# A second spiking layer with one PSUM sum, its carry on GpSimd, and the own tile's tail on both partition halves

## The diff under test

- Second layer: each block of 128 hidden units now takes two matmuls of 192 columns (high and low part of W2) that accumulate into the same 192 columns of PSUM.
- The carry is `v2 + b2`, added on GpSimd after the step before, and no longer `0.5 * v2 + half_b2` on VectorE. VectorE then has three instructions per step: `u2 = 0.5 * carry2 + PSUM`, the new potential, the result.
- Own tile: a third transpose (channels 64 to 191) precedes the tail's, so that the tail lies on both partition halves. The copies out of PSUM become one instruction, as do the two that make the high part, and the low part of the tail is computed from the same partitions that it is written to.

```diff
-                    last = nc.tensor.matmul(lif_ps[:, 0:2 * C], spikes[:, m, n, :],
-                                            w2_parts[:, m, :, :].rearrange("p a c -> p (a c)"), start=m == 0,
-                                            stop=m == M - 1)
+                    for part in range(2):
+                        last = nc.tensor.matmul(lif_ps[:, 0:C], spikes[:, m, n, :], w2_parts[:, m, part, :],
+                                                start=m == 0 and part == 0, stop=m == M - 1 and part == 1)
...
                 nc.tensor.transpose(misc_ps[:, 0:P], x1[:, 0, 0:P], ident[:])
+                nc.tensor.transpose(misc_ps[:, P:2 * P], x1[:, 0, C - P:C], ident[:])
                 nc.tensor.transpose(misc_ps[0:TAIL, P:2 * P], x1[:, 0, P:C], ident[:]).then_inc(x1T_written, 1)
...
-                nc.scalar.activation(x1T_main[q % T_RING][:, n, :], misc_ps[:, 0:P], ACT.Identity)
-                nc.scalar.activation(x1T_tail[q % T_RING][:, n, :], misc_ps[0:TAIL, P:2 * P], ACT.Identity).then_inc(x1T_ready, 1)
+                nc.scalar.activation(x1T[q % T_RING][:, :, P * n:P * n + P],
+                                     misc_ps[:, 0:2 * P].rearrange("p (g q) -> p g q", g=2),
+                                     ACT.Identity).then_inc(x1T_ready, 1)
...
-                nc.scalar.activation(x1n_hi[:, 0:P * count], main, ACT.Identity)
-                nc.scalar.activation(x1n_tail[0:TAIL, 0:P * count], tail, ACT.Identity).then_inc(hi_ready, 1)
+                nc.scalar.activation(x1n[:, :, 0:P * count], x1T[q % T_RING][:, :, 0:P * count],
+                                     ACT.Identity).then_inc(hi_ready, 1)
...
-                nc.vector.tensor_tensor(x1n_lo[:, cols], main, x1n_hi[:, cols].bitcast(F32), ALU.subtract)
-                nc.vector.tensor_tensor(x1n_tail[TAIL:P, cols], tail, x1n_tail[0:TAIL, cols].bitcast(F32),
-                                        ALU.subtract).then_inc(lo_ready, 1)
+                nc.vector.tensor_tensor(x1n_lo[:, cols], values[:, 0, cols], x1n[:, 0, cols].bitcast(F32), ALU.subtract)
+                nc.vector.tensor_tensor(x1n[TAIL:P, 1, cols], values[TAIL:P, 1, cols],
+                                        x1n[TAIL:P, 1, cols].bitcast(F32), ALU.subtract).then_inc(lo_ready, 1)
...
-                land("carry2", nc.vector.scalar_tensor_tensor(carry2[:], v2[:], 0.5, half_b2[:], ALU.mult, ALU.add))
...
-                land("low sum", nc.vector.tensor_tensor(carry2[:], lif_ps[:, C:2 * C], carry2[:], ALU.add))
...
-                nc.vector.tensor_tensor(u2[:], lif_ps[:, 0:C], carry2[:], ALU.add).then_inc(y_read, 1)
...
+                nc.vector.scalar_tensor_tensor(u2[:], carry2[:], 0.5, lif_ps[:, 0:C], ALU.mult, ALU.add)\
+                    .then_inc(y_read, 1)
...
+                nc.gpsimd.tensor_tensor(carry2[:], v2[:], b2_rows[:], ALU.add).then_inc(carry2_ready, 1)
...
+                second_carries(i, range(0, 4))
                 if 0 <= i - 2 < T:
                     inverse_root2(i - 2)
                 if 0 <= i < T:
                     mix(i)
+                second_carries(i, range(4, SLOTS))
```

More of the change, by code:

```diff
@@ L141, in spiking_moe_kernel @@
         w2_parts = sb("w2_parts", [P, M, 2, C], F32R)
-        half_b2 = sb("half_b2", [P, C])
+        b2_rows = sb("b2_rows", [P, C])
         xT = [sb(f"xT{r}", [CUT + 1, 2, S]) for r in range(COL_RING)]
@@ L182, in spiking_moe_kernel @@
         own_x1 = sb("own_x1", [P, OWN_RING, C])
-        x1T_main = [sb(f"x1T_main{r}", [P, LONGEST, P]) for r in range(T_RING)]
-        x1T_tail = [sb(f"x1T_tail{r}", [TAIL, LONGEST, P]) for r in range(T_RING)]
-        x1n_hi = sb("x1n_hi", [P, LONGEST * P], F32R)
+        x1T = [sb(f"x1T{r}", [P, 2, LONGEST * P]) for r in range(T_RING)]
+        x1n = sb("x1n", [P, 2, LONGEST * P], F32R)
         x1n_lo = sb("x1n_lo", [P, LONGEST * P], F32R)
-        x1n_tail = sb("x1n_tail", [P, LONGEST * P], F32R)
         u1 = sb("u1", [P, M, LONGEST, P])
@@ L262, in spiking_moe_kernel @@
         y_read = sem("y_read")
+        v2_ready = sem("v2_ready")
+        carry2_ready = sem("carry2_ready")
         result_ready = sem("result_ready")
@@ L304, in _ @@
                 (half_b1[:], b1.rearrange("(m p) -> p m", p=P)),
-                (half_b2[:], b2.rearrange("(a c) -> a c", a=1).to_broadcast([P, C])),
+                (b2_rows[:], b2.rearrange("(a c) -> a c", a=1).to_broadcast([P, C])),
             ):
@@ L415, in lif1 @@
                 tokens = slice(0, P * count)
-                hi, lo, tail = x1n_hi[:, tokens], x1n_lo[:, tokens], x1n_tail[:, tokens]
+                hi, lo, tail = x1n[:, 0, tokens], x1n_lo[:, tokens], x1n[:, 1, tokens]
                 terms = ((w1_hi, hi), (w1_lo, hi), (w1_hi, lo), (w1_tail_hi, tail), (w1_tail_lo, tail))
@@ L489, in weights_high @@
                     nc.scalar.activation(half_b1[:], half_b1[:], ACT.Identity, scale=0.5)
-                    nc.scalar.activation(half_b2[:], half_b2[:], ACT.Identity, scale=0.5)
                     nc.scalar.activation(w2_raw, w2_raw, ACT.Identity, scale=0.5).then_inc(halved, 1)
@@ L547, in normalize_own @@
                 act.wait_ge(rstd2_ready, t + 1)
[L548 to L551, removed]
+                for g in range(2):
+                    values = x1T[q % T_RING][:, g, P * n:P * n + P]
+                    last = nc.scalar.activation(values, values, ACT.Identity,
+                                                bias=shift2[:, g:g + 1], scale=rstd2[:, g:g + 1])
                 last.then_inc(normed, 1)
@@ L558, in high @@
                 act.wait_ge(lif1_done, units_before[q])
-                main = x1T_main[q % T_RING][:, 0:count, :].rearrange("p n q -> p (n q)")
-                tail = x1T_tail[q % T_RING][:, 0:count, :].rearrange("p n q -> p (n q)")
-                nc.scalar.activation(x1n_hi[:, 0:P * count], main, ACT.Identity)
-                nc.scalar.activation(x1n_tail[0:TAIL, 0:P * count], tail, ACT.Identity).then_inc(hi_ready, 1)
+                nc.scalar.activation(x1n[:, :, 0:P * count], x1T[q % T_RING][:, :, 0:P * count],
+                                     ACT.Identity).then_inc(hi_ready, 1)
             def potential_inputs(q, unit):
@@ L711, in low @@
                 dve.wait_ge(hi_ready, q + 1)
-                main = x1T_main[q % T_RING][:].rearrange("p n q -> p (n q)")[:, cols]
-                tail = x1T_tail[q % T_RING][:].rearrange("p n q -> p (n q)")[:, cols]
-                nc.vector.tensor_tensor(x1n_lo[:, cols], main, x1n_hi[:, cols].bitcast(F32), ALU.subtract)
-                nc.vector.tensor_tensor(x1n_tail[TAIL:P, cols], tail, x1n_tail[0:TAIL, cols].bitcast(F32),
-                                        ALU.subtract).then_inc(lo_ready, 1)
+                values = x1T[q % T_RING]
+                nc.vector.tensor_tensor(x1n_lo[:, cols], values[:, 0, cols], x1n[:, 0, cols].bitcast(F32), ALU.subtract)
+                nc.vector.tensor_tensor(x1n[TAIL:P, 1, cols], values[TAIL:P, 1, cols],
+                                        x1n[TAIL:P, 1, cols].bitcast(F32), ALU.subtract).then_inc(lo_ready, 1)
             def compare_logits(i):
@@ L808, in chain_spikes @@
                 nc.vector.tensor_scalar(spikes[:, blocks, n, :], u, 1.0, None, ALU.is_ge).then_inc(chain_done, 1)
[L810 to L815, removed]
-                land("carry2", nc.vector.scalar_tensor_tensor(carry2[:], v2[:], 0.5, half_b2[:], ALU.mult, ALU.add))
             def second_potentials(q, n):
                 t = groups[q][0] + n
-                need("carry2")
+                dve.wait_ge(carry2_ready, t + 1)
                 dve.wait_ge(lif2_done, t + 1)
-                land("low sum", nc.vector.tensor_tensor(carry2[:], lif_ps[:, C:2 * C], carry2[:], ALU.add))
-            def second_sums(q, n):
-                need("low sum")
-                nc.vector.tensor_tensor(u2[:], lif_ps[:, 0:C], carry2[:], ALU.add).then_inc(y_read, 1)
+                nc.vector.scalar_tensor_tensor(u2[:], carry2[:], 0.5, lif_ps[:, 0:C], ALU.mult, ALU.add)\
+                    .then_inc(y_read, 1)
             def second_spikes(q, n):
@@ L831, in second_spikes @@
                 dve.wait_ge(y_read, t + 1)
-                land("v2", nc.vector.scalar_tensor_tensor(v2[:], u2[:], 1.0, u2[:], ALU.is_lt, ALU.mult))
+                nc.vector.scalar_tensor_tensor(v2[:], u2[:], 1.0, u2[:], ALU.is_lt, ALU.mult).then_inc(v2_ready, 1)
                 dve.wait_ge(own_kept, t + 1)
@@ L851, in _ @@
                     chains = plan["chain"].get((i, slot), [])
-                    for piece in seconds:
-                        second_carry(*piece)
                     for piece in chains:
@@ L920, in _ @@
                     for piece in seconds:
-                        second_sums(*piece)
                         second_spikes(*piece)
@@ L978, in sums_of_tiles, with second_carry, second_carries @@
                     .then_inc(halves_ready, 1)
+            def second_carry(t):
+                if t == 0:
```

(13 more changed lines are left out.)

## The program it belongs to

```
x = x + moe(_gn(x))                  # 32 images, 1024 tokens, 192 channels; 4 experts, top 2
x = x + spiking(_gn(x))

def lif_multistep(x):                # scan over the leading axis, here the 32 images
    def step(v, xt):
        v = v + (xt - v) / 2
        s = (v >= 1)
        v = v * (1 - s)
        return v, s
h  = x @ W1.T + b1                   # 192 -> 768
s1 = lif_multistep(h)
y  = s1 @ W2.T + b2                  # 768 -> 192
s2 = lif_multistep(y)
```

## The kernel as it stood

| | before |
|---|---|
| time, median of 3 | 588.52 us (588.14 to 589.91) |
| the profiled execution, its time / span of the slowest core | 589.44 / 587.6 us |
| spans of the 8 cores | 578.6 to 587.6 us |
| busy: TensorE matmul / load | 556.7 (95%) / 536.3 (91%) us |
| busy: VectorE / ScalarE / GpSimd | 530.1 (90%) / 369.2 (63%) / 314.3 (53%) us |
| chain that ended last | TensorE 39%, VectorE 21%, GpSimd 19%, issue 9% |
| second layer, matmul L436, 192 of them | 43.9 us, 365 ns each |
| VectorE carry L816 | 11.3 us, 354 ns each |
| tail's low part L715, 64x256 | 16.9 us, 1130 ns each |

### Profiler output for the unedited kernel

One profiled execution on the slowest core, in us unless ns is written; L12 is line 12 of the kernel. 1 busy time (PEld: TensorE's weight loads), 2 busy tenths in 40 slices (PEclk: granted clock), 3 DMA queues, 4 the chain that ended last, 5 costly groups with the idle time before them and its releaser, 6 DMA issues.

```text
span 587.6 us, 11937 instructions; the slowest of 8 cores (578.6 to 587.6 us)
## 1 busy us (share of the span) xinstructions
PE 556.7 (95%) x3614; PEld 536.3 (91%) x3614; DVE 530.1 (90%) x1735; ACT 369.2 (63%) x976; POOL 314.3 (53%) x492
## 2 busy tenths in 40 slices
PE   6689999999999999999999999999999999999985
PEld 6688999998999999998999999899999999899884
DVE  6558899999999999999999999999999999979865
ACT  2457765766667575776757576676757577675621
POOL 1237744666545456665545566654546666455410
PEclk8989999999999999999999999999999999999968
DMA  8923333332233343312334343323434331111000
GB/s 211 235 60 109 109 107 109 122 108 89 42 101 122 109 122 108 118 55 73 107 108 123 108 122 90 85 60 105 121 109 122 109 108 52 30 57 69 0 8 21
DMA packets 15739, 56.15 MB, mean 96 GB/s; under 512 B 2743, under 2 KB 8252, under 8 KB 12604
## 3 DMA queue, kind: packets, MB, share of 16 engines
q1 hardware_dynamic: 15676, 55.40, 33.0%
HBM read 52.25 MB, written 3.15 MB: 94 GB/s over the span
## 4 chain that ended last, share of the span: by engine, by line
PE 39%; DVE 21%; POOL 19%; issue 9%; ACT 3%; SPq 3%; POOLq 3%; DMA 3%; DVEq 0%; ACTq 0%
POOL mixed L963 11%; PE f_ps L336 7%; PE f_ps L338 7%; PE f_ps L376 7%; PE lif_ps L421 6%; DVE bn L633 6%; PE f_ps L377 5%; POOL halves L974 4%; POOL halves L977 3%; DMA xT<-x_cols 3%; POOLq L927 3%; PE f_ps L421 2%; SPq L307 2%; DVE v L807 1%; PE lif_ps L436 1%
## 5 line engine op out<-in xcount | busy, mean ns | idle before, releaser
L963 POOL TENSOR_TENSOR mixed<-gelu,mixed 128x192 f32<-128x192 f32 x256 | 137.4, 569 | 25.6 <-DVE mixed L777 25.6
L336 PE MATMUL f_ps<-fc_w,xT 96*128 96x196 f32 x512 | 128.5, 332 | 5.7 <-ACT gelu L507 3.7
L376 PE MATMUL f_ps<-fc_main,hT_main 128*128 128x192 f32 x512 | 129.3, 334 | 1.7 <-ACT hT_tail L523 0.3
L338 PE MATMUL f_ps<-fc_w,xT 97*128 97x196 f32 x512 | 127.9, 330 | 0.0
L947 POOL TENSOR_TENSOR rstd<-var,minus_half 128x2 f32<-128x2 f32 x32 | 22.4, 701 | 194.0 <-DVE var L707 194.0
L377 PE MATMUL f_ps<-fc_tail,hT_tail 68*128 68x192 f32 x512 | 125.2, 325 | 0.0
L336 PEld LDWEIGHTS f_ps<-fc_w,xT 96*128 96x128 f32 x512 | 91.1, 191 | 7.0 <-ACT gelu L507 4.6
L338 PEld LDWEIGHTS f_ps<-fc_w,xT 97*128 97x128 f32 x512 | 91.7, 190 | 0.0
L376 PEld LDWEIGHTS f_ps<-fc_main,hT_main 128*128 128x128 f32 x512 | 84.4, 189 | 6.9 <-issue 4.9
L377 PEld LDWEIGHTS f_ps<-fc_tail,hT_tail 68*128 68x128 f32 x512 | 90.4, 190 | 0.0
L633 DVE BATCH_NORM_STATS2 bn<-xT 96x6 f32<-96x512 f32 x128 | 79.9, 675 | 9.4 <-DMA xT<-x_cols 9.4
(11 more groups left out here) (105 smaller groups left out, 1140.5 us busy)
## 6 DMA issues: line engine op xcount, KB each, us to landing
xT<-x_cols SPq DMA_DIRECT2D x32, 768.0 KB, 7.3
xs<-x_rows SPq DMA_DIRECT2D x32, 768.0 KB, 4.7
out<-result SPq DMA_DIRECT2D x32, 96.0 KB, 4.3
w_raw<-w_t SPq DMA_DIRECT2D x1, 576.0 KB
u<-w_t SPq DMA_DIRECT2D x1, 384.0 KB
u<-w_t SPq DMA_DIRECT2D x2, 192.0 KB
fc_w<-fc_cat SPq DMA_DIRECT2D x2, 73.5 KB
fc_main<-fc_rows SPq DMA_DIRECT2D x1, 96.0 KB
```

Source lines behind the costliest of these rows:

```text
L336: nc.tensor.matmul(f1_out[p % 2][:, a, :], cols[0:CUT, 0, tile], fc1_w[0:CUT, 0, :], start=True, stop=False)
L338: last = nc.tensor.matmul(f1_out[p % 2][:, a, :], cols[:, 1, tile], fc1_w[:, 1, :], start=False, stop=True)
L376: nc.tensor.matmul(f2_out[p % 2][:, a, :], hT_main[:, tile], fc2_main[:], start=True, stop=False)
L963: last = nc.gpsimd.tensor_tensor(mixed[i % 2][:, j, 0:C].rearrange("p (e u) -> p e u", e=E), gelu[i % 2][:, j, :].rearrange("p (e u) -> p ...
```

## On the chip

Faster: a run takes 1.5% less time than it did.

The changed kernel takes 579.54 us (median of 4 runs); the kernel before took 588.33 us beside it. The ratio is 0.9846, with a 95% interval of 0.9813 to 0.9879: about 1.5% faster. The forecast was 602 us. Slow runs, in which the cores of one die show a lower granted clock (one of the four after, at 644.41 us with 0.85 to 0.89), are in the medians but in none of the ratios; the other three runs after took 578.60 to 580.31 us.

A forecast was written before the change was run, and what follows sets the result against it. The prediction took TensorE and VectorE as both almost full, with the price of the new second-layer matmuls on TensorE deciding. It summed 588.5 + 31 (TensorE work) - 19 (VectorE relief) + 2 (last images) to about 602 us, range 585 to 613.

The forecast's parts named there:

- The narrow matmuls run at half the column rate: Second layer on TensorE: twelve fp32r matmuls of 192 columns at 0.165 us each cost 1.98 us, 0.87 us more per image.
- VectorE gives back 19 us of that, some 0.6 us an image, for the addition and the carry: VectorE loses one 0.35 us addition and the carry, about as long: near 0.6 us an image after overlap, 19 us in all.
- waits of some 1.5 us per pair of images: Waits in stages now led by VectorE and GpSimd, an estimate; with VectorE's relief they absorb about half of the 31 us.
- The new GpSimd addition fits idle time: On GpSimd, the added carry addition fits the idle time before its next root or behind the mixing; no time in the sum.
- The last three images add 2 us: At the kernel's end, the last three images each wait for their own sums, adding about 2 us.
- The stated other side: Second layer: 192 columns at full rate, load floor about 0.11 us, twelve cost 1.33 us; about 584 us; chance of faster 0.17.

## Looking back

### Why the forecast was wrong

**Main cause of the outcome.** The kernel became 1.5% faster mainly because VectorE has one addition less per image, and VectorE's time set the length of an image. (That it does so in a ring with GpSimd's mixing is read from the chains of waits; no run took time out of the mixing.) With nothing changed but one PSUM sum from narrow matmuls, and so one addition less on VectorE, the kernel took 581.3 us against 587.7, and an image 16.58 us against 16.84 (the changed kernel has 16.59). With the wide matmul put back but still one addition less (only the high half of its result is read), the changed kernel is no slower (577.5 us). In the kernel before, with nothing taken away, the last addition moved to an earlier place in its slot gains nothing (589.0 us against 588.6). The rest lies in the last image: TensorE's idle time ahead of its group sums fell from 1.88 to 0.17 us, and with it went the stretch at half clock on six of eight cores.

**The narrow matmuls run at half the column rate.** This step failed, and it decided the sign. The forecast put twelve fp32r matmuls of 192 columns at 1.98 us. They take 1.32 to 1.37 us. It had read fp32r matmuls of 128 columns at 0.110 us each as a halved column rate, and rejected the load of 128 weight columns as the cause because four plain fp32 matmuls of 64 columns took 0.39 us in the chain of waits, 0.098 us each. That quotient was misread. The loads of those same four, on the weight side of the kernel before, are

```profile
299.71 0.53 PEld L387 LDWEIGHTS misc_ps<-sums,ones 128*128 128x128 f32 x4
```

with 0.191 us for one, so they start (0.53 - 0.19) / 3 = 0.113 us apart. That is the pace of the fp32r matmuls of 128 and of 192 columns as well. So what a narrow fp32r matmul pays here reads as the load of its weights, about 0.11 us, at 128 and at 192 columns; 256 columns take 0.118 to 0.124 us. (Plain fp32 matmuls of 192 columns take 0.16 us each, two in 0.33 us; the forecast had taken their pace for the fp32r ones.) No run varied the weight columns, so the load as the cause is read from the rows, while the price itself is measured. The price of the change on TensorE was thus 0.21 to 0.26 us per image for the sum, not 0.87, and with the transpose's 0.11 us about 0.35, some 11 us in all and not 31. The Trainium skill, "TensorE: Matmul & The Clock Gate", section "LDWEIGHTS (loading the stationary operand)", states that a load takes the number of weight columns over 1.2 in ns. By that, 128 columns take 107 ns, an estimate from that page; the measured spacing of 110 to 114 ns agrees.

**VectorE gives back 19 us of that, some 0.6 us an image, for the addition and the carry.** The relief was real: busy time fell by 25.3 us, the tail's 5.2 us included. But the two instructions taken away are not worth the same. The addition of the low half, taken away alone, shortened an image by 0.26 us although TensorE paid 0.21 us more. The carry, moved alone to GpSimd, shortened it by 0.08 us (586.9 us against 588.8), and on top of the one sum by nothing (16.56 to 16.59 us with both, 16.58 without). The forecast also spoke of waits of some 1.5 us per pair of images that would absorb part of the price, but its sum has no term for them.

**The new GpSimd addition fits idle time.** Half right. The first carry of a pair runs in idle time, and that half of the pair became 0.50 us shorter with the carry moved alone. The second runs behind the mixing, and that half became 0.34 us longer. There GpSimd's sums of the tiles start 0.55 us later, but VectorE waits no longer for them (3.5 us in all, before 5.6); what grew by just that much is VectorE's own subtraction for the low part of the activations, from 0.455 to 0.791 us on average. Where it started 0.05 us behind the carry on GpSimd it took 0.82 us, and 0.47 us where no carry stood ahead of it. In the changed kernel that subtraction is short again (0.44 us), and VectorE waits 22.9 us for the sums instead; since TensorE is 99.8% busy there, no run shows that this wait costs time. The Trainium skill, "SBUF — State Buffer", section "Who interferes with whom", states that a VectorE instruction with two SBUF inputs contends with a GpSimd instruction that reads SBUF, and that the order of issue decides which of them is held up; the 0.82 and 0.47 us agree, for VectorE started second in the first case and first in the second.

**The last three images add 2 us.** Wrong in sign. The stretch from the last image's mixing to the end, at its longest among the eight cores, became 4.5 us shorter. Before, TensorE idled 1.88 us ahead of the last image's group sums, and behind that six of eight cores ran at a granted clock of 0.50, the 1.2 GHz level; thirty matmuls of 128 columns took 6.11 us on one of them. After, the idle time is 0.17 us, the clock stays at 1.00, the 2.4 GHz level, until TensorE's last wait, which begins 9 to 10 us before the end, and they take 3.35 us. By the runs with one part alone, about 1.15 us of that idle time went with the own tail (0.73 us with it alone) and about 0.57 with the second layer (1.31 us on most cores). Filling that idle time in the kernel before with dummy matmuls, and changing nothing else, kept the clock at 1.00 on all cores and made it 0.4% faster (586.2 us against 588.8). The forecast had only longer waits of the last images in its sum and did not ask what a shorter one would do to the clock. This part of the gain is less certain than the steady one: it is read from one execution of each kernel, and in others of the changed kernel the mean clock of the slowest cores was lower (0.976 to 0.979 against 0.983 to 0.990), so the clock may fall there too.

**The stated other side.** Beside its main line the forecast named another outcome: full column rate with a load floor of 0.11 us, 1.33 us for twelve matmuls, a relieved VectorE that wins, about 584 us. This is what happened, and the forecast gave faster a chance of 0.17. Its time was 4.5 us too long. It had no term for the clock in the last images, but it gave no sum for the rest either, so it stays open how the 4.5 us divide.

**What stays open.** The changed kernel is full on TensorE (99.8% busy between 200 and 300 us), yet with the wide matmul back, which gives TensorE 0.2 us an image, it took 577.5 us against 579.5, the two intervals of the ratio overlap, and the mean image takes 16.57 us in both. The trace of that run has GpSimd's mixing at the head of the chain, so the two limits lie close; how much either would give alone was not measured. Nor was it tried to leave the carry on VectorE beside the new tail, which the numbers above make look as good.

### What to carry to other kernels

Price a narrow matmul by what matmuls of the nearest widths and the same type cost in the trace, not by its columns alone (here 128 and 192 fp32r columns cost the same 0.11 us), and read the pace from the starts of the load rows, not from a quotient of the chain of waits, whose pieces are cut where one instruction hands over to the next. Where two engines wait for each other in a ring, taking away one wait can move it to their next meeting, as moving the last addition earlier did here; taking away work on the engine that leads is what shortened an image. At the end of a kernel, a wait of TensorE costs twice if the clock falls behind it: look at the granted clock of all cores there.

### What the runs showed of the hardware that was not expected

- At a granted clock of 1.00, fp32r matmuls with 128 weight columns start 0.110 to 0.112 us apart with 128 moving columns, 0.110 to 0.114 with 192, 0.118 to 0.124 with 256 and 0.185 with 384 (means of runs of 6 to 30 in the chains of waits).
- The same idle time does not treat all cores alike. Ahead of the last group sums, behind 1.88 us of idle TensorE the clock fell on 6 of 8 cores, behind 1.57 us on 5 or 6, behind 1.60 us on 3, and behind 1.31 us and less on none, in one execution of each kernel. Nor does the length of the idle time alone decide: one image earlier it fell on 2 cores behind 1.89 us (the second layer changed, the old tail kept), on 4 behind 1.89 us (the carry alone moved to GpSimd), on 2 behind 1.81 us (the changed kernel with the wide matmul), on one behind 1.34 us (the last addition moved earlier), and on none behind 1.79 us (the changed kernel).
- On a core whose clock fell, the last stretch was up to 3.7 us longer than on one whose clock held (48.9 and 45.2 us, the same kernel and execution).
